# Moving the second batch's projections six steps earlier under the first batch's attention, and starting its scans one step later

**Trace summary.** One profiled execution on the slowest core, in us unless ns is written; L12 is line 12 of the kernel. 1 busy time (PEld: TensorE's weight loads), 2 busy tenths in 40 slices (PEclk: granted clock), 3 DMA queues, 4 the chain that ended last, 5 costly groups with the idle time before them and its releaser, 6 DMA issues.

```text
span 1050.9 us, 22801 instructions
## 1 busy us (share of the span) xinstructions
PE 903.7 (86%) x9022; PEld 453.0 (43%) x9022; DVE 775.0 (74%) x1247; ACT 662.1 (63%) x1349; POOL 381.6 (36%) x577
## 2 busy tenths in 40 slices
PE   5999999998578789988798878889988999999872
PEld 3778777878323333344373322226422222222232
DVE  3667676775575668777458588796889999999855
ACT  2555565565236567765446656775767988988961
POOL 2754767766343431223444302242332112112110
PEclk8999999999867899999799999999999999999995
DMA  8000000200400043111320421022206000100000
GB/s 286 1 2 1 1 1 2 71 1 8 138 19 22 20 159 99 38 38 37 97 89 25 152 61 37 5 89 86 70 1 194 20 19 20 37 2 3 4 22 20
DMA packets 49341, 52.50 MB, mean 50 GB/s; under 512 B 8811, under 2 KB 40555, under 8 KB 49077
## 3 DMA queue, kind: packets, MB, share of 16 engines
q1 hardware_dynamic: 44948, 48.12, 14.9%
q0 software_dynamic: 4288, 2.94, 1.1%
HBM read 32.37 MB, written 19.68 MB: 50 GB/s over the span
## 4 chain that ended last, share of the span: by engine, by line
PE 50%; DVE 28%; ACT 8%; issue 7%; POOL 4%; DMA 2%; SPq 1%; DVEq 0%; ACTq 0%; POOLq 0%
DVE arena L1829 20%; PE banks L1515 10%; PE banks L1481 7%; PE banks L1413 4%; ACT arena L1667 4%; PE banks L740 3%; PE banks L485 3%; PE banks L495 2%; PE banks L1590 2%; PE banks L1598 2%; PE banks L673 2%; PE banks L735 1%; PE banks L699 1%; ACT arena L521 1%; PE banks L723 1%
## 5 line engine op out<-in xcount | busy, mean ns | idle before, releaser
L1829 DVE TENSOR_REDUCE arena<-banks 128x2 f32<-128x1024 f32 (+1 forms) x448 | 474.7, 1105 | 95.7 <-PE banks L1420 57.2
L1667 ACT ACTIVATE arena<-banks 128x512 f32<-128x512 f32 (+3 forms) x896 | 444.7, 550 | 145.2 <-PE banks L1481 80.2
L1515 PE MATMUL banks<-arena 128*9 128x256 f32 (+1 forms) x3328 | 259.5, 385 | 8.7 <-ACT arena L1680 6.2
L1481 PE MATMUL banks<-arena 61*128 61x512 bf16 (+4 forms) x896 | 170.9, 374 | 35.5 <-ACT arena L1667 29.1
L1413 PE MATMUL banks<-arena 56*128 56x512 bf16 (+3 forms) x896 | 168.8, 371 | 29.4 <-DVE arena L1829 26.2
L1293 POOL CAST arena<-arena 16x128 bf16<-16x128 f32 x32 | 9.0, 281 | 347.5 <-ACT arena L1732 343.6
L1481 PEld LDWEIGHTS banks<-arena 61*128 61x128 bf16 (+1 forms) x896 | 44.9, 93 | 202.1 <-ACT arena L1667 172.7
L1515 PEld LDWEIGHTS banks<-arena 128*9 128x9 f32 x3328 | 50.3, 89 | 137.0 <-issue 85.2
L1413 PEld LDWEIGHTS banks<-arena 56*128 56x128 bf16 x896 | 45.4, 96 | 54.3 <-DVE arena L1829 48.4
L1303 POOL DMA_DIRECT2D arena<-arena x96 | 55.2, 579 | 10.7 <-POOL arena L1296 9.2
L521 ACT ACTIVATE arena<-banks,arena 128x128 f32<-128x128 f32 x128 | 46.4, 478 | 0.5 <-PE banks L504 0.5
(11 more groups left out here) (234 smaller groups left out, 1390.5 us busy)
## 6 DMA issues: line engine op xcount, KB each, us to landing
arena<-k_products SPq DMA_DIRECT2D x32, 224.0 KB
arena<-q_products SPq DMA_DIRECT2D x64, 112.0 KB
q_products<-arena SPq DMA_DIRECT2D x16, 384.0 KB, 3.4
k_products<-arena SPq DMA_DIRECT2D x16, 384.0 KB, 3.7
arena<-e_w SPq DMA_DIRECT2D x22, 256.0 KB, 3.3
arena<-arena POOLq DMA_DIRECT2D x96, 4.0 KB, 1.7
sorted_rows<-c_pads SPq DMA_DIRECT2D x2, 709.5 KB, 8.1
arena<-sorted_rows SPq DMA_DIRECT2D x2, 709.5 KB, 4.8
```

What stands on the lines that cost most here:

```text
L1481: ins = nc.tensor.matmul(bank(S_BANK + (q + par) % SCORES)[:, o:C], Ks[n % NS][rows, x, kt * P:(kt + 1) * P], Qs[n % NS][rows, c, x, o:C], ...
L1515: ins = nc.tensor.matmul(PS[h * VROWS:h * VROWS + VW, AV_BANK, o:end], V[:, b, kt, HG * g + h, :], Pr[u % PROBS][:, h, o:end], start=(kt = ...
L1667: s_.activation(Pr[s % PROBS][:, h, o:C], bank(S_BANK + q % SCORES)[:, o:C], ACT.Exp) \
L1829: v_.tensor_reduce(of, two_banks, AX.X, ALU.max).then_inc(ring_dve, 1)
```

**Timings so far.**

- time, median of 3 (lowest to highest): 1053.03 us (1052.89 to 1053.09)
- the profiled execution: its time, its span: 1053.03 us, 1050.9 us
- PE busy: 903.7 us (86%)
- DVE busy: 775.0 us (74%)
- ACT busy: 662.1 us (63%)
- POOL busy: 381.6 us (36%)
- chain that ended last: PE 50%, DVE 28%, ACT 8%, issue 7%, POOL 4%
- mean granted clock of TensorE: 0.949

**Computes.**

```python
def mla_attention(x, Wq, Wdkv, Wuk, Wuv, Wo, ln_g, ln_b):
    b, t, _ = x.shape
    q = (x @ Wq.T).reshape(b, t, N_HEADS, HEAD_DIM).transpose(0, 2, 1, 3)
    latent = layernorm(x @ Wdkv.T, ln_g, ln_b)
    k = (latent @ Wuk.T).reshape(b, t, N_HEADS, HEAD_DIM).transpose(0, 2, 1, 3)
    v = (latent @ Wuv.T).reshape(b, t, N_HEADS, HEAD_DIM).transpose(0, 2, 1, 3)
    q = apply_rope(q)
    k = apply_rope(k)
    scores = jnp.einsum('bhqd,bhkd->bhqk', q, k) / np.sqrt(HEAD_DIM)
    scores = jnp.where(causal, scores, -jnp.inf)
    attn = jax.nn.softmax(scores, axis=-1)
    out = jnp.einsum('bhqk,bhkd->bhqd', attn, v).transpose(0, 2, 1, 3).reshape(b, t, D_MODEL)
    return out @ Wo.T
```

**Change tried.**

`scanned(u)` gives the first 7 units (before: 8) to the steps ahead of step 0, one each, and then two units a step for five steps (before: four); from unit 17 on it is as before. The end of the first layer and chunk 2's first projections go from step -9 to -8 (D17 from -7, -6 to -6, -5). Chunk 2's key side and all of chunk 3's projections go six steps earlier, chunk 3's query rotation ahead of its latent statistics, and the splitting into parts two to eight steps earlier. `barrier` and its semaphore are defined and not used.

```diff
+        phase_end = sem("phase_end")
...
+        def barrier(eng, n):
+
+            eng.drain().then_inc(phase_end, 1)
+            eng.wait_ge(phase_end, 4 * n)
...
-        LEADS, AHEAD = (12, 12), 8
+        LEADS = (12, 12)
...
         def scanned(u):
 
 
-            if u < AHEAD:
-                return u - AHEAD
-            if u < 2 * LEADS[0] - AHEAD:
-                return (u - AHEAD) // 2
+            if u < LEADS[0] - 5:
+                return u - LEADS[0] + 5
+            if u < LEADS[0] + 5:
+                return (u - LEADS[0] + 5) // 2
             if u < CROSS:
                 return u - LEADS[0]
             if u < CROSS + NT:
...
         def batch1_projections():
 
-            at = [(-9, e) for e in (("D16a", 15), ("D16b", 15), ("hn", 2), ("T0", 2), ("D16c", 15), ("Q", 2), ("lat", 2),
+            at = [(-8, e) for e in (("D16a", 15), ("D16b", 15), ("hn", 2), ("T0", 2), ("D16c", 15), ("Q", 2), ("lat", 2),
                                     ("ls", 2), ("q_rot", 2))]
-            at += [(-7, ("D17a", 15)), (-6, ("D17b", 15)), (-2, ("ln3", 3)),
-                   (6, ("ln", 2)), (7, ("KL", 2)), (7, ("xs3", 3)), (8, ("K", 2)), (8, ("hn", 3)), (9, ("V0", 2)),
-                   (9, ("k_rot", 2)), (10, ("T0", 3)), (11, ("Q", 3)), (12, ("lat", 3)), (13, ("ls", 3)), (13, ("q_rot", 3)),
-                   (16, ("ln", 3)), (17, ("KL", 3)), (18, ("K", 3)), (19, ("V0", 3)), (19, ("k_rot", 3))]
+            at += [(-6, ("D17a", 15)), (-5, ("D17b", 15)), (-2, ("ln3", 3)),
+                   (0, ("ln", 2)), (1, ("KL", 2)), (1, ("xs3", 3)), (2, ("K", 2)), (2, ("hn", 3)), (3, ("V0", 2)),
+                   (3, ("k_rot", 2)), (4, ("T0", 3)), (5, ("Q", 3)), (6, ("lat", 3)), (6, ("q_rot", 3)), (7, ("ls", 3)),
+                   (10, ("ln", 3)), (11, ("KL", 3)), (12, ("K", 3)), (13, ("V0", 3)), (13, ("k_rot", 3))]
             for m in (2, 3):
-                at += [(7 * m - 6 + 2 * d, ("q" + kind, m)) for d, kind in enumerate(("_part0", "_rem", "_part1", "_part2"))]
-                at += [(10 * m - 10 + d, ("k" + kind, m)) for d, kind in enumerate(("_part0", "_rem", "_part1", "_part2"))]
+                at += [(4 * m - 4 + 2 * d, ("q" + kind, m)) for d, kind in enumerate(("_part0", "_rem", "_part1", "_part2"))]
+                at += [(10 * m - 15 + d, ("k" + kind, m)) for d, kind in enumerate(("_part0", "_rem", "_part1", "_part2"))]
             return at
```

**Forecast.** No engine limits the stage throughout: PE is busiest, and time is lost where one in-order queue waits for a chain through others. Terms -7.4 + 4.0 = -3.4 us gave 1050.0 us, range 1045.5 to 1056.5.

**After the run.** Slower: a run takes 0.6% more time than it did.

On one chip, the kernel after the change took 1059.48 us (median of 4; 1058.64 to 1061.13) against 1053.06 us before (median of 4; 1052.89 to 1054.19): a ratio of 1.006 (95% interval 1.0043 to 1.0078), so 6.4 us slower. Run again on a second chip it took 1057.13 us against 1052.97 us there, ratio 1.004 (1.001 to 1.0071). The forecast was 1050.0 us in a range of 1045.5 to 1056.5.

The account below looks back on a forecast made before the run.

Parts of the forecast that it names:

- gain of 7.4 us: Stage from about 295 to 389 us: 5.4 us from chunk 3's query rotation, 2 us from chunk 2's key projections.
- the cost of the later maxima: Around step 4: second query half scanned one step later; PE stands 2.5 us more, chunk 3's query projection loses 1.5 us.
- the 2.5 us that it was given: Before step 4's scores: PE stands about 5 us instead of 2.48, as only the value projection covers the maxima's path.
- the low clock, which the prediction put at 1.5 us: After the wait for the later maxima: chunk 3's query projection runs while the clock is low, some 1.5 us more.
- the freed wait: Chunk 3's query rotation on POOL, put ahead of the latents' root: 3.1 us of PE waiting plus 2.3 us of clock, 5.4.
- The clock's share of the count: Ten-us stretch ahead of the rotation wait: 6.88 us busy at clock 0.66 rather than 1.00, about 2.3 us lost.
- The other 2 us of the gain: Chunk 2's key projections move into steps with two scans, where DVE limits and PE has gaps: estimated 2 us gained.
- The named rival: Chunk 2's key rotation on POOL precedes the maxima's split: step 4's scores up to 4 us later; 1056 us; slower 0.34.
- The other half of the rival: Projections around step 4's delayed scores all run at the low clock; with the POOL delay, 1056 us; chance of slower 0.34.

**Why the prediction was wrong.**

The forecast was 3.4 us faster, as a gain of 7.4 us less a cost of 4.0. The kernel became 6.4 us slower.

1. **The main cause.** A crowd of projection work on DVE at step 10, and scans whose maxima come a step later. The crowd makes PE wait 2.17 us ahead of some 17 us with TensorE's clock at its lower level (353 to 370 us). The later maxima make PE wait 3.09 us before step 4, inside another 17 us at the lower level (316 to 333 us). With both taken out of the new order (two DVE operations moved by one step, the maxima of block 1 transposed one step earlier) the kernel took 1049.27 us, a ratio to before of 0.9975 (0.9951 to 0.9999), where the unaltered new order gave 1.006 (1.0043 to 1.0078) and 1.004 (1.001 to 1.0071): the loss is gone, clear of the noise. With the two DVE operations moved alone it took 1051.66 us (1.0011, 0.9991 to 1.003). With the maxima early alone it took 1054.32 us (1.002, 0.9989 to 1.0051), which the times do not tell apart from the unaltered order. The stretch from the first scores to the keys of group 4, 101.0 and 102.5 us before and 107.1 and 108.4 us after, was 97.3 us with both, 100.3 us with the crowd spread and 100.2 us with the maxima early; the last is read from the fastest of that kernel's ten executions (1050.76 us), so it may overstate what the early maxima are worth.

2. **The step that failed first: an item is missing from the sum.** The prediction moved the projections as if only their own waits moved with them. It never laid out DVE's queue at the new steps. The scaling of the latent, part 2 of chunk 2 and the remainder of chunk 3 had stood at steps 16, 14 and 17, and were moved by six, four and seven steps (the splitting moved by four to seven, not by two to eight). So all three met at step 10 and held up DVE for 2.1 us; PE waited 2.17 us, and the clock was 0.50 from about 353 to 370 us, in which PE was busy nearly all the time at half speed. With the three spread over steps 9, 10 and 11 the wait was 0.97 us, the clock 1.00, and the stretch 7 us shorter. That is as much as the whole gain of 7.4 us as counted: with the projections moved and the scans left alone the kernel was no faster than before, 1052.55 us against 1050.65 us on that chip (1.0017, 0.9998 to 1.0036).

3. **The step that was mis-sized: the cost of the later maxima, put at 4.0 us.** The wait itself was foreseen: the transpose, the split on POOL and the DMA took 5.6 us after the change (317.70 to 323.35), and step 3 no longer covers them. PE's wait grew from 2.48 to 3.09 us only, since the value projection filled the rest. What was underestimated is all that comes with scanning later. With the scans and the end of the first layer changed alone the wait was 5.25 us, the kernel took 1060.34 us against 1050.65 us (1.0087, 1.0058 to 1.0115), and the stretch was 108.1 us, 5.6 to 7.1 us more than before. The wait is 2.8 us of that, near the 2.5 us that it was given, and 3.0 us of the stretch is what the earlier maxima brought once the crowd was spread. The rest is not laid out by a run; the low clock, which the prediction put at 1.5 us, is the likely part of it. In the whole change it lasted from about 316 to 333 us, where before it had recovered by 322 us, and the granted clock was 0.69 and 0.74 in 310 to 325 and 325 to 340 us, against 0.77 and 0.86. It is not the wait that brings it: the clock fell ahead of the wait, and with both alterations, where no such wait is left, it was low from about 315 to 329 us all the same. What makes it last longer than before was not settled.

4. **Right in the stage, not shown in the time: the freed wait, put at 5.4 us.** ACT's wait of 4.28 us for the rotation of chunk 3's queries is gone after the change. Alone, in the kernel before, the rotation put first cut that wait to 1.62 us; the clock of 360 to 370 us was 0.95, and the stretch fell to 95.0 us, by 6.0 to 7.5 us. The clock's share of the count, 2.3 us, was read from one profile with 0.66 there; a second profile of the same kernel had 0.83, by which it would have been 1.2 us (17% of 7.14 us busy). The whole kernel gained 0.9 us by the medians, with an interval that holds no gain (0.996 to 1.0012). A stage's gain was taken for the kernel's. The other 2 us of the gain, for chunk 2's key projections in the steps with two scans, no run shows: the new order with both causes taken out has a stretch of 97.3 us, no shorter than the 95.0 us that the rotation alone gave (one profile of each).

5. **The named rival was the wrong one.** A slower kernel was expected from the rotation of chunk 2's keys on POOL standing in front of the split of the maxima. In the trace after, that rotation ended at 317.98 us and POOL then still waited 0.47 us for the maxima, so it delayed nothing. The other half of the rival, projections that run at the low clock, did come. The side was named, the cause was not.

6. **My first theory after the result fell too.** It was that the earlier projections were the loss and the scans next to nothing. Putting the projections back gave 1060.34 us, no better; putting the scans back gave 1052.55 us.

The Trainium skill, page "TensorE: Matmul & The Clock Gate", section "Part 1: The HAM clock gate", says that the clock depends on how busy TensorE has been and knows two states here, 1.2 and 2.4 GHz. The trace agrees on the two levels: the granted clock was 0.50 or 1.00 in nearly every microsecond of the stretch. Short waits in the wrong place stood here before a loss far over their own length: 2.17 us of waiting before some 17 us at 0.50, and 0.97 us in the same place before 1.00. The wait alone does not set how long the low clock lasts, for with the maxima early 2.18 us of waiting stood before about 10 us of it.

**What to carry to other kernels.**

When work is moved in a list that several queues follow in order, write down for every engine what now stands side by side in its queue, above all on the engine that empties the banks: 2.1 us of foreign work in one piece held up TensorE for 2.17 us, and the same work in three pieces for 0.97 us. Work that is moved by different numbers of steps can meet where it never stood together. Count a wait of TensorE together with the clock behind it, and look at what expensive matmuls fall into that stretch. And test a saving in one stage on the whole kernel before it is put into a sum: 6 to 7.5 us saved in the stretch were 0.9 us by the medians here. Before one profile of a kernel is compared with one of another, see where each profiled execution lies among the timed ones.

**What was not expected of the hardware.**

The low clock of step 11 to 14 lasted much longer than the wait ahead of it, and with PE busy: 15.93 of the 17 us from 353 to 370 us in the first profile after, at a mean of 0.51. Nor did it last equally long behind the same wait: about 17 us in both profiles after and with the scans put back, about 10 us with the maxima a step earlier. And it does not follow from the order of work alone. Around 465 us the same instructions with the same short waits ran in both first profiles, 4.9 us apart; before, the eight matmuls of 128x256 took 0.62 us at 464.68, after the change 1.04 us at 469.76, and 1.4 us were lost there. On the three chips of the experiments single runs of the kernel before lay between 1046.04 and 1057.11 us, on the first chip between 1052.89 and 1054.19 us. The granted clock goes with it: the run of 1046.04 us had a mean of 0.955 and that of 1057.11 us one of 0.939. How much of the spread is the clock was not tried.
